# A convolutional layer with windowed linear attention: new orders of the engines' work, and an image loaded straight into its padded tile

## The chip, the cores and the metric

The kernel runs on one core of a Trainium2 chip. Its engines work side by side and meet only at semaphores: TensorE (PE in the rows) multiplies matrices into PSUM, VectorE (DVE), ScalarE (ACT) and GpSimd (POOL) work on elements, SyncE (SP) issues the DMAs. Each engine takes its own instructions strictly in the order in which they are written. The metric is the device time of one execution in microseconds, as the median of several runs.

## What is computed

Two layers follow each other on 16 images of 256 channels and 32 x 32 pixels, all in float32. The first (group norm, softmax attention, a projection and a residual) is not touched. The second, cut to what matters here:

```python
pos = conv(x, conv_w, 3x3, padding 1, one filter per channel)
x = x + pos + conv_b
# windows of 15 x 15 pixels (zero padded at the right and lower edge), 8 heads of 32 channels
qkv = xw @ wqkv.T + bqkv
q = softplus(q / |q|); k = softplus(k / |k|)          # per head
kv = einsum('bhnd,bhne->bhde', k, v) * 32 ** -0.5
ksum = sum_n(k) + 1e-6
out = einsum('bhnd,bhde,bhn->bhne', q, kv, 1 / (q . ksum))
x = out + x
x = x + ((x @ wfc1.T + bfc1) @ wfc2.T + bfc2)
```

## The kernel before

The second layer is `layer1` (from L929). An image lies in SBUF as two tiles t of 128 channels by 1024 pixels. The loop `for_images` (L1015) goes over the images; image 0, image 1 and the last two are written out, the others run in a loop of two images. Within image b, each engine mixes three things: the q, k and v of image b, the convolution of image b+1, and the end (attention, residual, MLP) of image b-1.

**TensorE** takes its products from the list `PRODUCTS1` (L919): `("kv", u)` are the keys and values of a pair of token tiles (there are nine tiles, so ("kv", 4) has one), `("q", t)` the queries, `("norm", t)` the sums of squares of q, `("den", t)` and `("num", t)` the denominator and numerator of attention of the image before, `("state", u)` the products of K and V of this image, and `("mlp", m)` the product with the matrix that fc1 and fc2 are folded into. All go to three PSUM slots in turn (`Slots`), so a product waits until the one three places before it has been read out. Products with x in front are sums of three terms (upper and lower halves of a split number), each a matmul of 512 columns (`product`, L1071).

**The chain of K.** VectorE adds the bias while it copies k and v out of PSUM (`add_bias`, L1378). ScalarE squares all of K (`k_square`, L1265), VectorE sums per head (`k_norms`, L1403), ScalarE takes the inverse root (`k_rnorm`, L1271), VectorE refines and applies it (`k_normalise`, L1412), ScalarE applies softplus (`k_softplus`, L1277, two passes over 2304 columns). The products "state" wait for that, and VectorE masks them into tables (`tables`, L1429).

**The chain of Q.** ScalarE copies and squares q (`q_parts`, L1228), takes the logarithm of the sums (`q_ln_norm`, L1242), GpSimd clamps it (`clamp_q`, L1563), ScalarE exponentiates (`q_rnorm`, L1251), GpSimd multiplies (`normalise_q`, L1570), ScalarE applies softplus (`q_softplus`, L1256).

**The end of the image before.** ScalarE makes the reciprocal of "den" (`reciprocal`, L1283), VectorE multiplies "num" with it (`weighted`, L1453), GpSimd adds the windowed image x1w (`add_attention`, L1575) and counts `x2_ready`, ScalarE makes the upper half (`upper_x2`, L1294) and GpSimd the lower (`lower_x2`, L1586, which counts `x2_l_ready`); "mlp" waits for both lower halves. VectorE adds bias and residual (`finish`, L1460), ScalarE puts the result back from windows to pixels (`reorder`, L1298), and SyncE stores it.

**The convolution of the next image.** SyncE loads the image to `y_in` (L1035), ScalarE copies it into the padded tile `y_pad` (`pad`, L1199) and starts the sum in the PSUM tile `conv` (`begin_conv`, L1206); VectorE adds eight taps one after the other (`convolve`, L1360). ScalarE then orders the pixels into windows, into one of two tiles x1w, and makes the upper half (`upper_x1`, L1215); GpSimd makes the lower half (`lower_x1`, L1581), which counts `x1_l_ready`. The products "kv" and "q" of an image wait for both. `upper_x1` of image b+1 writes the tile x1w that `add_attention` in image b reads, and so waits:

```python
act.wait_ge(tapped[t], 8 * (b + 1))
if needed(CT * (b - 1)):
    act.wait_ge(x2_ready, CT * (b - 1))
```

Called for image b+1, this is a wait for both `add_attention` that run in image b. GpSimd's order in an image is short:

```python
clamp_q(b, 0); clamp_q(b, 1); normalise_q(b, 0)
add_attention(sl, 1 - p, 0); add_attention(sl, 1 - p, 1)
lower_x2(b, 0); lower_x2(b, 1); normalise_q(b, 1)
lower_x1(b + 1, 1 - p, 0); lower_x1(b + 1, 1 - p, 1)
```

## Time and profile before

| | us |
|---|---|
| median of 3 runs | 3013.3 (3012.98 to 3013.32) |
| the profiled execution | 3013.95 |
| its span, first to last instruction | 3012.2 |
| of which the second layer, from its first instruction at 2083.3 | 929 |
| TensorE busy, of the span | 2654.4 (88%) |
| ScalarE busy | 1937.8 (64%) |
| VectorE busy | 1916.4 (64%) |
| GpSimd busy | 1856.7 (62%) |

The shares cover both layers, which have different limits. What a change in the second layer is worth has to be read from stretches behind 2083 us, and there from single images: who waits for whom, and which chain leads from one image to the next. In the forty slices of the page TensorE is mostly 80 to 90% busy there, and its granted clock is below full in most of them.

### The profile page before, as it was taken

What the parts mean: (1) busy time and instruction counts of PE and PEld (TensorE: products, weight loads), DVE (VectorE), ACT (ScalarE), POOL (GpSimd) and SP (SyncE); (2) the same over time, 40 slices, a digit from 0 to 9 for tenths busy, and PEclk for the clock granted to TensorE, in tenths of its full rate; (3) what the DMA queues carried; (4) which work ended last, traced back from release to release, by engine and by line L of the source; (5) the groups of instructions that cost most, each with busy time, mean ns of one, the idle gap of its engine ahead of it and who ended that gap; (6) DMA issues with size and microseconds to landing.
All of it is one profiled execution on the core that took longest, in us unless ns stands there. A gap on an engine that the chain in (4) does not pass through costs nothing. (4 is left out here: it accounts for less than half of the span.)

```text
span 3012.2 us, 36894 instructions
## 1 busy us (share of the span) xinstructions
PE 2654.4 (88%) x12136; PEld 2111.9 (70%) x12136; DVE 1916.4 (64%) x2013; ACT 1937.8 (64%) x2104; POOL 1856.7 (62%) x810
## 2 busy tenths in 40 slices
PE   4999999999999999999999999995698988989897
PEld 3777777777777777777777777774476777777676
DVE  3655646556465564655646556453788898888983
ACT  3666666666666666666666666663467677676764
POOL 2677677776777767777677776775235344453444
PEclk8999999999999999999999999997798989989899
DMA  3124222242222422224222242222010111101100
GB/s 98 43 65 111 70 63 70 64 110 70 63 70 65 109 70 63 70 60 114 70 63 70 61 112 70 49 70 83 15 43 29 42 42 42 42 28 42 42 29 29
DMA packets 56128, 189.35 MB, mean 63 GB/s; under 512 B 8083, under 2 KB 10390, under 8 KB 56086
## 3 DMA queue, kind: packets, MB, share of 16 engines
q1 hardware_dynamic: 56086, 188.80, 23.2%
q8 instruction: 25, 0.41, 0.1%
q14 instruction: 17, 0.14, 0.0%
HBM read 54.55 MB, written 33.55 MB: 29 GB/s over the span
## 5 line engine op out<-in xcount | busy, mean ns | idle before, releaser
L812 POOL TENSOR_TENSOR p_l<-p_f,p_u 128x1024 fp32r<-128x1024 f32 x512 | 1222.2, 2399 | 571.0 <-ACT p_u L531 568.8
L526 ACT ACTIVATE p_f<-slot 128x1024 f32<-128x1024 f32 x512 | 524.6, 1025 | 474.7 <-PE slot L379 471.4
L646 DVE TENSOR_REDUCE neg_max<-slot 128x1 f32<-128x1024 f32 x512 | 598.1, 1214 | 133.6 <-PE slot L352 132.9
L531 ACT CAST p_u<-p_f 128x1024 fp32r<-128x1024 f32 x512 | 537.6, 1050 | 16.2
L352 PE MATMUL slot<-key,qry 128*128 128x512 f32 x1024 | 315.7, 411 | 84.2 <-DVE yt L679 27.0
L398 PE MATMUL av<-p_l,v_on 128*128 128x512 f32 x1024 | 332.2, 406 | 43.4 <-POOL p_l L812 42.5
L377 PE MATMUL slot<-qry,key 128*128 128x512 f32 x1024 | 328.3, 402 | 14.8 <-DVEq L717 11.0
L393 PE MATMUL av<-p_u,v_on 128*128 128x512 f32 x1024 | 332.7, 406 | 5.2 <-DVE o_n L664 5.2
L1567 POOL TENSOR_SCALAR q_w<-q_w 128x1024 f32<-128x1024 f32 x32 | 88.4, 2765 | 403.0 <-ACT q_w L1247 403.0
L395 PE MATMUL av<-p_u,v_lo 128*128 128x512 f32 x1024 | 327.5, 401 | 0.0
L379 PE MATMUL slot<-qry,key 128*128 128x512 f32 x1024 | 321.9, 395 | 0.0
L352 PEld LDWEIGHTS slot<-key,qry 128*128 128x128 f32 x1024 | 183.4, 190 | 176.3 <-ACT p_f L526 39.0
L1373 DVE SCALAR_TENSOR_TENSOR conv<-y_pad,tap,conv 128x1024 f32<-128x1024 f32 x224 | 288.1, 1286 | 16.0 <-ACT conv L1212 11.2
L398 PEld LDWEIGHTS av<-p_l,v_on 128*128 128x128 f32 x1024 | 190.8, 191 | 110.1 <-POOL p_l L812 67.6
L377 PEld LDWEIGHTS slot<-qry,key 128*128 128x128 f32 x1024 | 191.8, 191 | 62.5 <-DVEq L717 11.6
L395 PEld LDWEIGHTS av<-p_u,v_lo 128*128 128x128 f32 x1024 | 195.7, 191 | 46.3
L379 PEld LDWEIGHTS slot<-qry,key 128*128 128x128 f32 x1024 | 194.7, 190 | 46.7
L393 PEld LDWEIGHTS av<-p_u,v_on 128*128 128x128 f32 x1024 | 183.6, 190 | 54.5 <-issue 10.1
L1144 PE MATMUL slot<-v,k_w 128*128 128x130 f32 x512 | 92.3, 347 | 117.5 <-ACT k_w L1281 117.5
L504 ACT ACTIVATE qk_u<-slot,vecs 128x1024 fp32r<-128x1024 f32 x64 | 71.4, 1116 | 170.2 <-PE slot L304 170.2
L664 DVE COPY o_n<-av 64x1024 f32<-64x1024 f32 x64 | 77.9, 1217 | 158.4 <-PE av L398 158.0
L1144 PEld LDWEIGHTS slot<-v,k_w 128*128 128x128 f32 x512 | 86.8, 257 | 120.9 <-ACT k_w L1281 119.6
(172 smaller groups left out, 5018.6 us busy)
## 6 DMA issues: line engine op xcount, KB each, us to landing
qry<-qk_u SPq DMA_DIRECT2D x128, 256.0 KB, 4.8
key<-qk_u SPq DMA_DIRECT2D x128, 256.0 KB, 4.7
xt<-in_x SPq DMA_DIRECT2D x16, 1024.0 KB, 7.0
yt<-in_x SPq DMA_DIRECT2D x16, 1024.0 KB, 4.9
key<-qk_l SPq DMA_DIRECT2D x64, 256.0 KB, 5.0
qry<-qk_l SPq DMA_DIRECT2D x64, 256.0 KB, 4.5
layer_out<-yt SPq DMA_DIRECT2D x16, 1024.0 KB, 4.8
y_in<-layer_out SPq DMA_DIRECT2D x16, 1024.0 KB, 4.9
```

The lines of the kernel that those rows point to most:

```text
L352: mm = nc.tensor.matmul(out[:, n], qry1[:, h % HEADS0, i * P:(i + 1) * P], key1[:, h % HEADS0, n], start=True, stop=True)
L377: nc.tensor.matmul(out[:, n], key1[:, h, jj], qry1[:, h, n], start=True, stop=False)
L379: mm = nc.tensor.matmul(out[:, n], key2[:, s, jj], qry2[:, s, n], start=False, stop=True)
L393: nc.tensor.matmul(av[:, n], upper, p_u[:, r, n], start=(j == 0), stop=False)
L395: nc.tensor.matmul(av[:, n], lower, p_u[:, r, n], start=False, stop=False)
L398: mm = nc.tensor.matmul(av[:, n], upper, p_l[:, r, n], start=False, stop=(j == JT - 1))
L526: nc.scalar.activation(p_f[:, g % WHOLE_RING, :], src[:], ACT.Exp, scale=SCALE).then_inc(it.free, 1)
L531: nc.scalar.copy(p_u[:, g % RING, :], p_f[:, g % WHOLE_RING, :]).then_inc(p_u_ready, 1)
L646: nc.vector.tensor_reduce(neg_max[:, i:i + 1], src[:], AX.X, ALU.max, negate=True).then_inc(it.free, 1)
L812: nc.gpsimd.tensor_tensor(p_l[:, g % RING, :], p_f[:, g % WHOLE_RING, :], p_u[:, g % RING, :].bitcast(F32), ALU.subtract).then_inc(p_l_rea ...
L1144: mm = nc.tensor.matmul(o[:, at_:at_ + P + 2], k_w[:, n, t * P:(t + 1) * P], v, start=(i == 0), stop=(i == len(mine) - 1))
L1373: nc.vector.scalar_tensor_tensor(out=image_view(to), in0=y_pad[:, t, dy:dy + SIDE, dx:dx + SIDE], scalar=tap[:, t, 3 * dy + dx:3 * dy + dx ...
```

## The change

1. **Orders.** `PRODUCTS1` has all five "kv" first, then "q", then "den" ahead of "norm". ScalarE, VectorE and GpSimd each get a new order within an image. VectorE's first two taps of tile 0 are done one image earlier.
2. **The bias of k and v** becomes a matmul: `kvb_rows` holds its upper and lower halves in rows of a tile, `row_pick` has ones in two rows, and each token tile starts with one more matmul of 512 columns. Reading PSUM out is a plain copy, which ScalarE does for tiles 1 and 3 and VectorE for 0, 2 and 4 (`copy_kv`).
3. **The residual of the MLP** becomes part of its matrix (the identity is added once, at the start), and `finish` is gone; ScalarE's `reorder` reads PSUM and adds the bias. `reciprocal` now waits for `x2_l_ready` instead of `out_ready`.
4. **The load** goes straight into the padded tile, one DMA for each t, in rows of 32 pixels; `y_in` and `pad` are gone. It waits until the eight taps of that tile are done.

```diff
-PRODUCTS1 = [("kv", 0), ("kv", 1), ("q", 0), ("kv", 2), ("kv", 3), ("q", 1), ("kv", 4), ("norm", 0),
-             ("den", 0), ("norm", 1), ("den", 1), ("num", 0), ("num", 1), ("state", 0), ("state", 1),
+PRODUCTS1 = [("kv", 0), ("kv", 1), ("kv", 2), ("kv", 3), ("kv", 4), ("q", 0), ("q", 1), ("den", 0), ("den", 1),
+             ("norm", 0), ("num", 0), ("norm", 1), ("num", 1), ("state", 0), ("state", 1),
...
-                if needed(CT * b):
-                    sp.wait_ge(centred, CT * b)
-                sp.dma_start(y_in[:], coming).then_inc(y_loaded, DMA)
+                for t in range(CT):
+                    if needed(8 * b):
+                        sp.wait_ge(tapped[t], 8 * b)
+                    sp.dma_start(y_pad[:, t, 1:SIDE + 1, 1:SIDE + 1], image_view(coming[:, t, :])).then_inc(y_loaded[t], DMA)
...
+            sp.wait_ge(framed, 1)
             load(0)
...
+                    nc.tensor.matmul(o[0:tokens, i * HALF:(i + 1) * HALF], row_pick[:, 0:tokens], kvb_rows[:],
+                                     start=True, stop=False)
...
+            def copy_kv(sl, b, u):
+
+                it = sl["kv", u]
+                act.wait_ge(it.full, it.filled)
...
+                for i, (n, (_, _, tokens)) in enumerate(list(enumerate(TILES))[2 * u:2 * u + 2]):
+                    at_ = i * HALF
+                    nc.scalar.copy(k_in[0:tokens, n, :], src[0:tokens, at_:at_ + C]).then_inc(k_added, 1)
+                    nc.scalar.copy(
+                        v1[0:tokens, n, :, 0:P],
+                        src[0:tokens, at_ + C:at_ + 2 * C].rearrange("p (t d) -> p t d", t=CT)).then_inc(
+                            it.free if i else v_added, 1)
...
-                for image_, windows in orders(res[:, m, :], x2[:, m, :]):
-                    nc.scalar.copy(image_, windows).then_inc(out_ready, 1)
+                for image_, windows in orders(res[:, m, :], it.tile[:]):
+                    nc.scalar.activation(image_, windows, ACT.Identity, bias=mlp_bias[:, m:m + 1]).then_inc(out_ready, 1)
...
                 if sl is not None:
-                    it = sl["kv", (NT - 1) // 2]
-                    act.wait_ge(it.free, it.filled)
+                    it = sl["q", 1]
+                    act.wait_ge(it.full, it.filled)
...
+            begin_conv(1, 0)
...
             def image(b, p, sl, first=False, last=False, nearly=False):
-                if not last:
-                    pad(b + 1, 0)
-                    pad(b + 1, 1)
-                    begin_conv(b + 1, 0)
+                copy_kv(sl, b, 1)
+                copy_kv(sl, b, 3)
+                k_square(sl, b)
                 q_parts(sl, b, 0)
+                k_rnorm(b)
                 q_parts(sl, b, 1)
-                k_square(sl, b)
+                if not first:
+                    reciprocal(sl, b, 0)
+                    reciprocal(sl, b, 1)
+                q_ln_norm(sl, b, 0)
                 if not last:
                     begin_conv(b + 1, 1)
-                q_ln_norm(sl, b, 0)
-                if not first:
-                    reciprocal(sl, b, 0)
+                k_softplus(b)
                 q_ln_norm(sl, b, 1)
...
-                add_bias(sl, b, 4)
+                copy_kv(sl, 4)
+                if not last:
+                    convolve(b + 1, 0, (5,))
+                k_norms(b)
                 if not last:
                     convolve(b + 1, 0, (6, 7))
-                k_norms(b)
-                split_v(sl, b)
-                if not last:
-                    convolve(b + 1, 1, (0, 1))
                 k_normalise(b)
                 if not first:
                     weighted(sl, b, 0)
+                split_v(sl, b)
+                if not first:
                     weighted(sl, b, 1)
                 if not last:
-                    convolve(b + 1, 1, range(2, 8))
+                    convolve(b + 1, 1, range(8))
```

ScalarE in the middle of an image, before. Lines L1279 and L1281 are the softplus of K, L1296 the upper halves x2_u, L1221 the first copy of the next image into windows; `tapped`, `x2_ready` and the like are the semaphores waited for.

```order
L1254 ACTIVATE q_w<-q_w,unlift 128x1024 [waits l1_q_clamped]
L1289 ACTIVATE x<-slot_1 128x1024 [waits l1_out_ready,slot1_full1]
L1292 ACTIVATE x<-x 128x1024 [waits slot1_free1]
...
L1279 ACTIVATE k_w<-k_w 128x2304 [waits l1_k_rn]
L1281 ACTIVATE k_w<-k_w 128x2304 [waits l1_k_step]
L1296 CAST x_u<-x 128x1024 [waits l1_x2_ready] x2
L1258 ACTIVATE q_w<-q_w 128x1024 [waits l1_q_n]
L1263 ACTIVATE q_s<-q_w 128x1024 [waits slot1_full2,l1_q_exp]
L1254 ACTIVATE q_w<-q_w,unlift 128x1024 [waits l1_q_clamped]
L1221 COPY x1wa<-x 128x450 [waits l1_x2_ready,l1_tapped0]
```

The same place after. L1262 is `q_ln_norm` (t = 0, later t = 1), L1211 `begin_conv`, L1297 and L1299 the softplus of K, L1314 an upper half x2_u, L1269 `q_rnorm`, L1220 and L1225 `upper_x1`.

```order
L1262 ACTIVATE q_w<-slot_0,tiny 128x1024 [waits slot1_full0]
L1211 ACTIVATE conv<-y_pad,vecs,centre 128x1024 [waits l1_q_ln,l1_y_loaded1,l1_tapped0]
L1297 ACTIVATE k_w<-k_w 128x2304 [waits l1_k_rn]
L1299 ACTIVATE k_w<-k_w 128x2304 [waits l1_k_step]
L1262 ACTIVATE q_w<-slot_2,tiny 128x1024 [waits slot1_full2]
L1314 CAST x_u<-x 128x1024 [waits l1_q_ln,l1_x2_ready]
L1269 ACTIVATE q_w<-q_w,unlift 128x1024 [waits l1_q_clamped]
L1220 COPY x1wb<-x 128x450 [waits l1_x2_ready,l1_tapped0]
...
L1225 CAST x_u<-x1wb 128x1024 [waits slot1_full0,l1_ordered]
L1314 CAST x_u<-x 128x1024 [waits l1_x2_ready]
L1269 ACTIVATE q_w<-q_w,unlift 128x1024 [waits l1_q_clamped]
```

The first logarithm of q has moved behind both reciprocals (L1307 and L1310, ahead of these rows), and the first copy into windows, with its wait for `x2_ready`, has moved from behind both x2_u to between them.

GpSimd in an image, before. L1567 is the clamp, L1573 the multiplication of q, L1579 `add_attention`, L1588 `lower_x2`, L1583 `lower_x1`.

```order
L1567 TENSOR_SCALAR q_w<-q_w 128x1024 [waits l1_q_ln] x2
L1573 TENSOR_TENSOR q_w<-q_f,q_w 128x1024 [waits l1_q_rn]
L1579 TENSOR_TENSOR x<-x1wb,x 128x1024 [waits slot1_free2]
L1579 TENSOR_TENSOR x<-x1wb,x 128x1024 [waits slot1_free0]
L1588 TENSOR_TENSOR x_l<-x,x_u 128x1024 [waits l1_x2_u_ready] x2
L1573 TENSOR_TENSOR q_w<-q_f,q_w 128x1024 [waits l1_q_rn]
L1583 TENSOR_TENSOR x_l<-x1wb,x_u 128x1024 [waits l1_x1_u_ready] x2
```

GpSimd in an image, after. L1590 is the clamp, L1602 `add_attention`, L1611 `lower_x2`, L1596 the multiplication of q, L1606 `lower_x1`.

```order
L1590 TENSOR_SCALAR q_w<-q_w 128x1024 [waits l1_q_ln]
L1602 TENSOR_TENSOR x<-x1wb,x 128x1024 [waits slot1_free1]
L1611 TENSOR_TENSOR x_l<-x,x_u 128x1024 [waits l1_x2_u_ready]
L1590 TENSOR_SCALAR q_w<-q_w 128x1024 [waits l1_q_ln]
L1602 TENSOR_TENSOR x<-x1wb,x 128x1024 [waits slot1_free0]
L1596 TENSOR_TENSOR q_w<-q_f,q_w 128x1024 [waits l1_q_rn]
L1611 TENSOR_TENSOR x_l<-x,x_u 128x1024 [waits l1_x2_u_ready]
L1606 TENSOR_TENSOR x_l<-x1wb,x_u 128x1024 [waits l1_x1_u_ready]
L1596 TENSOR_TENSOR q_w<-q_f,q_w 128x1024 [waits l1_q_rn]
L1606 TENSOR_TENSOR x_l<-x1wb,x_u 128x1024 [waits l1_x1_u_ready]
```

The second clamp has moved behind the first `add_attention` and the first `lower_x2`, and `lower_x2` and `lower_x1` of the two tiles no longer stand together.

## Rows read from the trace of the kernel before

**Rows 1.** Who waited for whom, 2174 to 2926 us: us in total, times, longest
```profile
PE slot L1144 <- ACT k_w L1281: 97.8, 14, 7.0
```

**Rows 2.** The chain that ended last, in time: start us, us, what, count
```profile
2914.54 4.67 POOL x_l L1588 x2
...
2919.25 5.86 PE slot L1074 x24
2925.11 1.56 PE slot L1144 x14
2926.67 18.14 PE slot L1074 x78
2944.81 1.72 PE slot L1126 x4
2946.53 2.67 PE slot L1159 x20
...
2978.02 11.20 PE slot L1159 x80
```

**Rows 3.** Timeline of POOL, one image: start us, us, engine line, operation, count [idle before]
```profile
2521.51 2.77 POOL L1567 TENSOR_SCALAR q_w<-q_w 128x1024 f32<-128x1024 f32 x1 [24.95 <-ACT q_w L1247]
2524.82 2.77 POOL L1567 TENSOR_SCALAR q_w<-q_w 128x1024 f32<-128x1024 f32 x1 [0.54 <-ACT q_w L1247]
2527.55 2.35 POOL L1573 TENSOR_TENSOR q_w<-q_f,q_w 128x1024 f32<-128x1024 f32 x1
2534.12 4.69 POOL L1579 TENSOR_TENSOR x<-x1wa,x 128x1024 f32<-128x1024 f32 x2 [4.22 <-DVE x L1458]
2538.75 4.71 POOL L1588 TENSOR_TENSOR x_l<-x,x_u 128x1024 fp32r<-128x1024 f32 x2
2543.40 2.43 POOL L1573 TENSOR_TENSOR q_w<-q_f,q_w 128x1024 f32<-128x1024 f32 x1
2545.77 4.80 POOL L1583 TENSOR_TENSOR x_l<-x1wa,x_u 128x1024 fp32r<-128x1024 f32 x2
```

**Rows 4.** Timeline of ACT, the same image
```profile
2519.08 1.21 ACT L1212 ACTIVATE conv<-y_in,vecs,centre 128x1024 f32<-128x1024 f32 x1 [0.31 <-DVE x L1373]
2520.22 1.09 ACT L1247 ACTIVATE q_w<-slot,tiny 128x1024 f32<-128x1024 f32 x1
2521.51 1.03 ACT L1289 ACTIVATE x<-slot 128x1024 f32<-128x1024 f32 x1 [0.19 <-ACT q_w L1247]
...
2523.53 1.10 ACT L1247 ACTIVATE q_w<-slot,tiny 128x1024 f32<-128x1024 f32 x1
...
2532.67 2.12 ACT L1279 ACTIVATE k_w<-k_w 128x2304 f32<-128x2304 f32 x1 [4.17 <-DVEq L1427]
...
2536.86 1.03 ACT L1296 CAST x_u<-x 128x1024 fp32r<-128x1024 f32 x1
...
2542.88 1.44 ACT L1221 COPY x1wa<-x 128x450 f32<-128x450 f32 x5
...
2545.32 1.45 ACT L1221 COPY x1wa<-x 128x450 f32<-128x450 f32 x5
```

**Rows 5.** Timeline of DVE, the last image, the chain of K
```profile
2947.90 2.55 DVE L1407 TENSOR_REDUCE ksq<-k_w 128x72 f32<-128x2304 f32 x1 [2.30 <-ACT k_w L1269]
...
2953.13 0.52 DVE L1415 TENSOR_TENSOR knw<-krn,ksq 128x72 f32<-128x72 f32 x1 [1.03 <-ACT krn L1275]
...
2957.23 1.22 DVE L1458 TENSOR_TENSOR x<-slot,x 128x1024 f32<-128x1024 f32 x1 [0.22 <-DVEq L1427]
```

**Rows 6.** Timeline of PE, the first products of image 0 and of image 1
```profile
2121.53 0.74 PE L1074 MATMUL slot<-w_u,x_u 128*113 128x512 f32 x1 [9.26 <-POOL x_l L1583]
...
2173.80 0.49 PE L1074 MATMUL slot<-w_u,x_u 128*113 128x512 f32 x1 [2.03 <-POOL x_l L1583]
```

**Rows 7.** Busy time by stretch: PE, PEld, DVE, ACT, POOL (instructions), PEclk, DMA, GB/s
```profile
2121.00:2127.00 6.00, 5.47 (x13) 4.05 (x14) 0.00 (x1) 1.16 (x1) 0.38 (x1) 0.50 0.00 0
```

**Rows 8.** DMA issues of the page: operation, engine, count, KB each, us to landing
```profile
y_in<-layer_out SPq DMA_DIRECT2D x16, 1024.0 KB, 4.9
```

More of the change, by code:

```diff
@@ L1022, in for_images @@
             before = U0 + U + (B // 2 - 2) * 2 * U
-            image(B - 2, 0, Slots(slots, products1(False), before))
+            image(B - 2, 0, Slots(slots, products1(False), before), nearly=True)
             image(B - 1, 1, Slots(slots, products1(False), before + U), last=True)
@@ L1057, in _, with image @@
             load(1)
-            def image(b, p, sl, first=False, last=False):
+            def image(b, p, sl, first=False, last=False, nearly=False):
                 if not isinstance(b, int) or b + 2 < B:
@@ L1070, in _, with product @@
         def _(pe):
-            def product(o, left, right):
+            def product(o, left, right, begun=False):
                 terms = [(l, r) for (lu, ll), (ru, rl) in zip(left, right) for l, r in ((lu, ru), (lu, rl), (ll, ru))]
                 for n, (l, r) in enumerate(terms):
-                    mm = nc.tensor.matmul(o, l, r, start=(n == 0), stop=(n == len(terms) - 1))
+                    mm = nc.tensor.matmul(o, l, r, start=(n == 0 and not begun), stop=(n == len(terms) - 1))
                 return mm
@@ L1173, in mlp, with image @@
                 mm.then_inc(to.full, 1)
-            def image(b, p, sl, first=False, last=False):
+            def image(b, p, sl, first=False, last=False, nearly=False):
                 for what, i in products1(first):
@@ L1266, in k_square @@
                 act.wait_ge(k_added, NT * (b + 1))
+                for u in (1, 3):
+                    it = sl["kv", u]
+                    act.wait_ge(it.free, it.filled)
                 if needed(9 * b):
@@ L1309, in _ @@
             act.wait_ge(centre_made, 1)
-            act.wait_ge(framed, 1)
-            for t in range(CT):
-                pad(0, t)
             for t in range(CT):
@@ L1458, in weighted @@
                 nc.vector.tensor_tensor(x2[:, t, :], it.tile[:], x2[:, t, :], ALU.mult).then_inc(it.free, 1)
-            def finish(sl, images, m):
-                it = sl["mlp", m]
-                dve.wait_ge(it.full, it.filled)
-                src = it.tile
-                nc.vector.scalar_tensor_tensor(out=x2[:, m, :], in0=src[:], scalar=mlp_bias[:, m:m + 1], in1=x2[:, m, :],
-                                               op0=ALU.add, op1=ALU.add).then_inc(it.free, 1)
             dve.wait_ge(vectors_in, 2 * DMA)
@@ L1477, in _ @@
             dve.wait_ge(mlp_made, 1)
+            dve.wait_ge(consts, 1)
+            for m in range(CT):
+                nc.vector.tensor_tensor(early[m][:, m * P:(m + 1) * P], early[m][:, m * P:(m + 1) * P], ident[:],
+                                        ALU.add).then_inc(mlp_made, 1)
+            dve.wait_ge(mlp_made, 3)
             for m in range(CT):
@@ L1508, in image @@
                     weighted(sl, b, 0)
+                split_v(sl, b)
+                if not first:
                     weighted(sl, b, 1)
                 if not last:
-                    convolve(b + 1, 1, range(2, 8))
+                    convolve(b + 1, 1, range(8))
                 tables(sl, b, 0)
                 tables(sl, b, 1)
-                if not first:
-                    finish(sl, b, 0)
-                    finish(sl, b, 1)
+                if not last and not nearly:
+                    convolve(b + 2, 0, (0, 1))
                 tables(sl, b, 2)
@@ L1520, in _ @@
                 weighted(tail_slots, B, t)
-            for m in range(CT):
-                finish(tail_slots, B, m)
         @block.gpsimd
@@ L1592, in _, with image @@
                 lower_x1(0, 0, t)
-            def image(b, p, sl, first=False, last=False):
+            def image(b, p, sl, first=False, last=False, nearly=False):
                 clamp_q(b, 0)
+                if not first:
+                    add_attention(sl, 1 - p, 0)
+                    lower_x2(b, 0)
                 clamp_q(b, 1)
+                if not first:
+                    add_attention(sl, 1 - p, 1)
                 normalise_q(b, 0)
                 if not first:
-                    add_attention(sl, 1 - p, 0)
-                    add_attention(sl, 1 - p, 1)
-                    lower_x2(b, 0)
                     lower_x2(b, 1)
+                if not last:
+                    lower_x1(b + 1, 1 - p, 0)
                 normalise_q(b, 1)
                 if not last:
-                    lower_x1(b + 1, 1 - p, 0)
                     lower_x1(b + 1, 1 - p, 1)
```

93 lines of the change are left out of this document (52 added, 41 removed).

## The prediction

> **What bounds the kernel now.** Only the second layer changes, so I read its steady images alone. The list of waits comes first: between 2174 and 2926 us TensorE waits 14 times, 97.8 us in all, for ScalarE's softplus of K [rows 1]. That is 7.0 us in each image and looks like the thing to remove. The chain that ended last says otherwise, and a reader should put it beside the waits. It runs from the key, value and query products (78 matmuls in 18.14 us, so 0.2326 us each) over norm (1.72), den (2.67) and ScalarE into POOL's queue, through that queue to x2_l, and only then to the two MLP products (5.86), the third state (1.56) and the next image's products [rows 2]. K's softplus is not on it. POOL's own timeline shows why: from the first clamp at 2521.51 to the last lower_x1 at 2550.57 it has 24.3 us of work and only 0.54 and 4.22 us of holes [rows 3]. Image b+1 cannot start before that queue has run out. So an image costs the time from its first product to the first clamp, plus 24.3 us, plus POOL's holes. Its period now is (2926.67 - 2173.80) / 14 = 53.78 us [rows 2, 6].
>
> **The change, walked through one image.** Zero is the start of ("kv", 0) in an image between 1 and 14. A result is seen on another engine some 0.2 us after it ends.
>
> TensorE. Nine bias matmuls of the same width come on top: 9 x 0.2326 = 2.1 us. The five kv tiles now stand first: 63 matmuls, done at 14.65. The 24 of q end at 20.2, den 0 and 1 at 22.9 and 25.6, norm 0 at 27.3, num 0 at 30.1 (2.8: 11.20 us are four such products), norm 1 at 31.8, num 1 at 34.7 [rows 2]. All slots that these need are free by then, since ScalarE copies tiles 1 and 3 and VectorE 0, 2 and 4.
>
> The chain of K. VectorE has the last k_in at 15.3; the square takes 2.1 (half of the 4.19 from 2532.67 to 2536.86), the reduction and the clamp 2.6, two taps 2.6 and the normalising 4.1 (2953.13 to 2957.23), which gives 26.8 [rows 4, 5]. So K itself is early, as the change means it to be.
>
> ScalarE, however, is in order. After the square come q_parts 0, the small k_rnorm at 20.6 and q_parts 1, to 23.5, then both reciprocals. Each is 2.02 (2521.51 to 2523.53), and the second waits for den 1 and ends at 25.8 + 2.0 = 27.8. q_ln_norm 0 is 1.29 long and is seen by POOL at 29.1 [rows 4]. Before, POOL began 53.78 - 29.1 - 0.2 = 24.5 us into the image (the period less its queue and the hand-over) [rows 3]. The new order puts the first clamp 4.6 us later. Then begin_conv (1.14) to 30.25, k_softplus (4.19) to 34.4, q_ln_norm 1 to 35.7, upper_x2 0 seen at 37.0 [rows 4].
>
> POOL's queue, which is now mixed: clamp 0 from 29.1 to 31.8 (2.73 each), add_attention 0 to 34.2 (2.32 each), then lower_x2 0 waits for upper_x2 0 until 37.0: a hole of 2.8. lower_x2 0 ends at 39.3, clamp 1 at 42.0, add_attention 1 at 44.35. normalise_q 0 ends at 46.7 [rows 3].
>
> Here lies the worst new wait. ScalarE's next instruction after q_rnorm 0, at 37.7, is upper_x1 of the next image. It overwrites the x1w tile that both add_attentions read and waits for x2_ready of both, so until 44.6. Queued behind it stand upper_x2 1, q_rnorm 1 and the second upper_x1; TensorE and POOL wait for them. upper_x1 0 takes 2.44 (2542.88 to 2545.32) to 47.0, upper_x2 1 is seen at 48.25, and lower_x2 1 can run only then, a second hole of 1.55 us, to 50.6. After it lower_x1 0, normalise_q 1 and lower_x1 1 (2.40, 2.37, 2.40) end at 57.8 [rows 3, 4]. By 49.0 + 2.44 = 51.5 the last upper_x1 is done, in time.
>
> TensorE again. The states start at 34.75, with no wait left for K, and are done by about 39.5. The MLP products need both lower_x2 and start at 50.7: the wait of 7.0 is not gone, it has become one of 11 us further on. At full clock they and the third state take 5.86 + 1.5, so the next kv 0 could start at 58.0, level with POOL's 57.9 [rows 2, 3].
>
> The clock. After an idle stretch of 9.26 us TensorE came back at a granted clock of 0.50, its 1.2 GHz level, and started 13 matmuls in 5.47 us, 0.42 each in place of 0.23 [rows 6, 7]. An idle stretch of 11 us should do the same to the MLP products. Bounds: no low clock, 0; all of those 5.3 us low, 2.5 us lost. I take 2.0, nearer to the row than to nothing. That gives a period of about 59.8 us, 6.0 more than 53.78; without the clock 57.9, 4.1 more.
>
> What is removed or moved at no price: the two pads (2.0 us of ScalarE) and the finishes of VectorE (2.6) leave engines that have idle time; eight copies of 256 columns go to ScalarE before 14.9, where it waits for q anyway; the residual is in the matrix m; the bias is in the products. If that cover were gone, they would cost their own length, up to 3 us an image.
>
> **The load.** Each image now comes in two DMAs of 4096 rows of 128 bytes. The first is released at 23 us into image b and wanted at 51.5, the second at 47 and wanted at 90: windows of 28 and 43 us. The nearest row moves twice the bytes in 4.9 us, in rows of 4 KB [rows 8]. A lower bound is half of it, 2.5. For an upper bound I let a short row cost as much as one of 4 KB: 4096 are 16 times the 256 of that transfer, 78 us. I take some 5 to 15, since a row of 4 KB is mostly bytes: hidden. The Trainium skill, DMA: Bandwidth & Descriptors, section Specifications, says that a transfer reaches line rate only from 512 bytes on, and this speaks against the change. By its measured table (section Bandwidth) a packet costs at least some 10.5 ns, an estimate of 2.7 us for 256 packets on each of 16 engines; no row here shows it. By that page too the load is hidden and the sum the same; its 512-byte rule is what keeps rival E in the list.
>
> **Ends.** The start: the load now waits for the zeroed frame and the weights stand behind it, and three small VectorE operations on the bias row are added; 0 to 8 us, I take 2. Image 0 has no attention of an earlier image, so none of the new waits: its POOL queue ends at about 47.2 by the same walk, against 2173.80 - 2121.53 = 52.3, so -5 [rows 6]. The last image: no begin_conv and no upper_x1; x2_l is ready at 47.9, the MLP ends at 55.6 with a low clock, the third state at 57.1, and the tail starts at 59.6 in place of 2978.02 - 2926.67 = 51.4, so +8; the tail loses one VectorE pass, -1.5 [rows 2].
>
> Sum: 2 - 5 + 14 x 6.0 + 8 - 1.5 = +87.5. The profiled execution took 3013.95 us (span 3012.2), 0.65 above the median of 3013.3. I forecast 3101 - 1 = 3100.
>
> **The rivals.**
> A. The forecast, around 3100.
> B. The same waits, but TensorE's clock stays up in the MLP products: 14 x 4.1 + 2 - 5 + 5 - 1.5 = +58, 3071. Against it: idle stretches of 7 and 9 us were followed by a low clock before.
> C. As meant: the 7.0 us on K vanish and nothing follows. Period 53.78 - 7.0 - 0.5 + 2.1 = 48.4, -80 in all with the ends, 2933. This needs POOL's first clamp by 48.4 - 24.4 = 24.0 us into an image, where den 1 alone ends at 25.6. For it: the wait is real [rows 1]. Against it: the chain [rows 2].
> D. Not slower: POOL's queue runs without holes. The mechanism is its place behind q_ln_norm 0; the price is 29.1 + 24.3 + 0.1 = 53.5 us, equal to now, so 3010 to 3016. It decides if the first clamp starts within 29.4 us and neither lower_x2 waits. For it: VectorE may be quicker with K. Against it: ScalarE's order alone sets both holes, and K has 3.4 us of slack there.
> E. The load comes late. If short rows cost what long ones do, two loads an image take 156 us and the kernel goes past 4000; at 35 us a load begin_conv comes some 7 us late and the time is 3013 + 88 + 14 x 7 = 3200. The first load decides from 28 us on. Against it: the 4.9 us of twice the bytes [rows 8].
>
> **How the numbers follow.** A 0.60, B 0.18, C 0.06, D 0.06, E 0.04, and 0.06 for a smaller loss than B (holes half as long, some 3040). A walk of this kind may be off by 1 us an image, 14 us. The range goes from 3040 (the smaller loss) to 3124 (A with 2.5 for the clock and its error) and leaves out C, D, E and half of the smaller loss, 0.19. This kernel's runs agree within 0.02%, and about 0.2%, 6 us, is what a measurement can tell from no change. Faster: C and a little of D, 0.08. Same: the rest of D, 0.04. Slower 0.88.
>
> **What would show it.** In the profile after: the wait of TensorE on K gone and one of about 11 us on x2_l in its place, the first clamp 29 us into an image, two holes in POOL's queue (2.8 and 1.6), ScalarE idle about 7 us before upper_x1 0 with the second add_attention as its releaser, a granted clock of 0.5 around the MLP products, periods near 60 us. The prediction is wrong if POOL's first clamp comes at 24 us, if begin_conv waits for DMA, or if TensorE does not wait for x2_l.

## The result, and the profile after

The changed kernel takes 3103.8 us (median of 4 runs, 3102.4 to 3105.4) against 3013.3 in the same comparison: a ratio of 1.030, 95% interval 1.0282 to 1.0318, so 90 us slower. The profiled span is 3100.6 us, 88.4 more than before. By stretches, read from the first product of an image (the matmul with the bias, L1117):

| | before | after | difference |
|---|---|---|---|
| image 0 starts at | 2121.53 | 2119.92 | -1.6 |
| image 0, to the start of image 1 | 52.27 | 46.09 | -6.2 |
| images 1 to 14, each | 53.76 | 59.96 | 14 x 6.20 = +86.8 |
| image 15 and the tail | 85.8 | 95.2 | +9.4 |

Image 1 starts at 2166.01 and image 15 at 3005.42, which gives (3005.42 - 2166.01) / 14 = 59.96. Before, the first product of image 15 starts at 2926.43; the prediction counted from 2926.67, where the chain in [rows 2] meets that image, and so has 53.78. The loss is made in the steady images.

Who waited for whom after, 2174 to 3000 us (us in total, times, longest). This answers to [rows 1]:

```profile
POOL q_w L1590 <- ACT q_w L1262: 442.2, 14, 32.2
PE slot L1078 <- POOL x_l L1611: 157.2, 14, 11.3
...
ACT x1wa L1220 <- POOL x L1602: 45.7, 7, 6.5
ACT x1wb L1220 <- POOL x L1602: 45.6, 7, 6.5
POOL x_l L1611 <- ACT x_u L1314: 42.0, 28, 1.7
```

The wait for K is gone. In its place TensorE waits 11.2 us in each image for `lower_x2` (L1611), and two waits stand there that before did not have: ScalarE 6.5 us in each image ahead of the windows of the next image (L1220), for the additions of GpSimd, and GpSimd twice for an upper half x2_u.

GpSimd's timeline in one image, which answers to [rows 3]; the image starts at 2467.39:

```profile
2496.61 2.76 POOL L1590 TENSOR_SCALAR q_w<-q_w 128x1024 f32<-128x1024 f32 x1 [31.07 <-ACT q_w L1262]
2499.34 3.31 POOL L1602 TENSOR_TENSOR x<-x1wb,x 128x1024 f32<-128x1024 f32 x1
2504.39 2.36 POOL L1611 TENSOR_TENSOR x_l<-x,x_u 128x1024 fp32r<-128x1024 f32 x1 [1.74 <-ACT x_u L1314]
2506.72 2.77 POOL L1590 TENSOR_SCALAR q_w<-q_w 128x1024 f32<-128x1024 f32 x1
2509.45 2.34 POOL L1602 TENSOR_TENSOR x<-x1wb,x 128x1024 f32<-128x1024 f32 x1
2511.76 2.36 POOL L1596 TENSOR_TENSOR q_w<-q_f,q_w 128x1024 f32<-128x1024 f32 x1
2515.44 2.36 POOL L1611 TENSOR_TENSOR x_l<-x,x_u 128x1024 fp32r<-128x1024 f32 x1 [1.32 <-ACT x_u L1314]
```

The first clamp comes 29.2 us into the image, 4.9 later than before: there it stands at 2521.51 [rows 3], and the first product of that image at 2497.25, so 24.3 us. And the queue has two holes. ScalarE beside it, which answers to [rows 4]:

```profile
2503.27 1.05 ACT L1314 CAST x_u<-x 128x1024 fp32r<-128x1024 f32 x1 [0.18 <-ACT q_w L1262]
2504.22 1.14 ACT L1269 ACTIVATE q_w<-q_w,unlift 128x1024 f32<-128x1024 f32 x1
2511.89 1.45 ACT L1220 COPY x1wb<-x 128x450 f32<-128x450 f32 x5 [6.52 <-POOL x L1602]
2513.37 1.04 ACT L1225 CAST x_u<-x1wb 128x1024 fp32r<-128x1024 f32 x1
2514.32 1.04 ACT L1314 CAST x_u<-x 128x1024 fp32r<-128x1024 f32 x1
```

TensorE, by the chain of work that ended last (start, us, what, count), two images in a row; the MLP's 24 matmuls took 5.86 us in [rows 2]:

```profile
2517.93 8.42 PE slot L1078 x24
...
2578.09 7.45 PE slot L1078 x24
```

Behind the idle stretch they take 7.45 and 8.42 us in turn. The busy time by stretch (PE, PEld, DVE, ACT, POOL with instructions, then PEclk), which answers to [rows 7], has the reason: the granted clock is 0.50 in the stretch in which the MLP begins, the level of 1.2 GHz, and back at 0.99 behind it.

```profile
2507.00:2517.90 10.90, 0.00 (x0) 0.00 (x0) 10.46 (x12) 5.95 (x14) 9.58 (x5) 0.64 0.29 37
2517.90:2523.50 5.60, 5.57 (x13) 4.42 (x14) 2.58 (x2) 4.13 (x5) 5.60 (x3) 0.50 0.26 23
2523.50:2527.70 4.20, 4.20 (x27) 3.62 (x26) 0.00 (x0) 3.97 (x8) 1.33 (x1) 0.99 0.00 0
```

The load, from the list of DMA issues, in place of [rows 8]:

```profile
y_pad<-layer_out SPq DMA_DIRECT2D x32, 512.0 KB, 5.4
```

### The profile page after: what moved, and what is told of

Its sections match the earlier page's. It is cut to its first block and busy times, and to the rows that moved or that the text cites. A ratio compares the mean times of both kernels' runs of the same rounds, so it can differ in the third digit from the quotient of the medians.

```text
span 3100.6 us, 37237 instructions
## 1 busy us (share of the span) xinstructions
PE 2687.3 (87%) x12280; PEld 2131.2 (69%) x12280; DVE 1787.6 (58%) x1858; ACT 1956.3 (63%) x2200; POOL 1871.9 (60%) x815
## 5 line engine op out<-in xcount | busy, mean ns | idle before, releaser
L1590 POOL TENSOR_SCALAR q_w<-q_w 128x1024 f32<-128x1024 f32 x32 | 89.9, 2809 | 504.1 <-ACT q_w L1262 504.1
L1078 PE MATMUL slot<-x_u,m_u 128*128 128x512 f32 x128 | 67.8, 530 | 175.0 <-POOL x_l L1611 175.0
L1078 PEld LDWEIGHTS slot<-x_u,m_u 128*128 128x128 f32 x128 | 32.7, 256 | 185.6 <-issue 137.2
```

Source lines behind the costliest of these rows:

```text
L1078: mm = nc.tensor.matmul(o, l, r, start=(n == 0 and not begun), stop=(n == len(terms) - 1))
```

## The experiments

The theory: GpSimd's queue sets the period; it starts late because ScalarE has both reciprocals ahead of its first logarithm of q, and it gets holes because ScalarE's upper halves come late, one of them behind a wait for both additions. TensorE pays once more by its clock. The first rivals: the position of that logarithm is the whole cause; or a new part of the change costs the time, not the orders.

### Upper half ahead of the windows

```diff
                 q_rnorm(b, 0)
+                if not first:
+                    upper_x2(b, 1)
                 if not last:
                     upper_x1(b + 1, 1 - p, sl, 0)
-                if not first:
-                    upper_x2(b, 1)
```

> The changed kernel with one swap in ScalarE's order: upper_x2 1 stands ahead of upper_x1 0, as before the change. Theory (the wait for both add_attentions holds up upper_x2 1 and so lower_x2 1): the second hole in GpSimd's queue (1.3 us) goes, lower_x2 1 starts 1.3 us earlier, and the MLP, the third state and GpSimd's last two pieces with it; 14 images x 1.3 = 18 us, 3086 us. Rival (the queue of GpSimd is full anyway and that hole costs nothing): 3104 us, no change.

Measured: 3080.2 us (3078.4 to 3081.0), ratio to before 1.0219 (1.0202 to 1.0236). It gives back 24 us. GpSimd's second hole is gone (the multiplication of q runs straight into `lower_x2`), and TensorE waits less. GpSimd's timeline:

```profile
2506.80 2.37 POOL L1596 TENSOR_TENSOR q_w<-q_f,q_w 128x1024 f32<-128x1024 f32 x1
2509.11 2.38 POOL L1611 TENSOR_TENSOR x_l<-x,x_u 128x1024 fp32r<-128x1024 f32 x1
```

TensorE's timeline, the first matmul of the MLP:

```profile
2511.62 0.79 PE L1078 MATMUL slot<-x_u,m_u 128*128 128x512 f32 x1 [9.93 <-POOL x_l L1611]
```

9.93 in place of 11.2 us is the hole of 1.3. The other 0.3 an image is clock, since the MLP then takes some 7.6 us in most images (8.4 and 8.0 in the first two) in place of 7.9.

### TensorE kept busy ahead of the MLP

Forty matmuls of 512 columns on weights, into the slot that the MLP then overwrites; they compute nothing that is used.

```diff
+                if m == 0:
+                    for i in range(FILLERS):
+                        nc.tensor.matmul(o[:, halves[i % 2]], w_u[:, 0, 0:P], w_u[:, 1, 0:HALF], start=True, stop=True)
+                pe.wait_ge(x2_l_ready, CT * images)
```

The wait for x2_l stood at the head of `mlp` and now stands behind the fillers.

> The changed kernel with 40 matmuls that compute nothing needed, issued into the slot of mlp 0 before TensorE waits for x2_l: some 9.3 us of work in the 11.3 us that it stood idle. They do no work of the computation and are overwritten. Theory (the idle stretch lets the granted clock fall to 0.5 and the MLP products pay for it): the 24 MLP matmuls take 5.6 us instead of 7.5 to 8.4, GpSimd's queue then ends at the same moment as the third state, and an image takes 2.2 us less: 14 x 2.2 = 31, and some 4 in the last image and the tail, 3069 us, granted clock near 1.00 in the steady images. Rival (the clock costs nothing, since GpSimd's queue ends late anyway): 3104 us.

Measured: 3075.4 us (3074.8 to 3075.9), ratio 1.0204 (1.0187 to 1.0221). Work that is thrown away makes the kernel 28 us faster. That is less than expected, and TensorE's timeline shows where the rest is. The fillers leave 2.2 us of idle time, behind which most MLPs run at the full clock (first matmul 0.50 us, 24 in 5.86), but four in fourteen don't: those at 2395, 2627 and 2917 begin with a matmul of 0.79 or 0.80 us, and the one at 2220 takes 7.40 us for its 24. TensorE's timeline, three of the images:

```profile
2336.99 0.50 PE L1079 MATMUL slot<-x_u,m_u 128*128 128x512 f32 x1 [2.12 <-POOL x_l L1615]
...
2394.74 0.80 PE L1079 MATMUL slot<-x_u,m_u 128*128 128x512 f32 x1 [2.25 <-POOL x_l L1615]
...
2453.96 0.50 PE L1079 MATMUL slot<-x_u,m_u 128*128 128x512 f32 x1 [2.15 <-POOL x_l L1615]
```

From one row to the next are 57.75 us, and 59.22 where the clock was low.

### The logarithm of q ahead of the reciprocals

```diff
-... ("q", 1), ("den", 0), ("den", 1), ("norm", 0), ("num", 0), ("norm", 1), ...
+... ("q", 1), ("norm", 0), ("den", 0), ("den", 1), ("num", 0), ("norm", 1), ...
```

```diff
                 q_parts(sl, b, 1)
+                q_ln_norm(sl, b, 0)
                 if not first:
                     reciprocal(sl, b, 0)
                     reciprocal(sl, b, 1)
-                q_ln_norm(sl, b, 0)
```

> The changed kernel with norm 0 ahead of den 0 on TensorE and q_ln_norm 0 ahead of both reciprocals on ScalarE. Theory (what sets the rest of GpSimd's queue is not its first clamp but upper_x2 0, which stands on ScalarE behind both reciprocals, begin_conv and K's softplus): the first clamp comes 4.3 us earlier, 25 us into an image, the hole before lower_x2 0 grows from 1.7 to about 6 us, and the time stays within 6 us of 3104; den 1 comes 1.7 us later, which may cost 0.4 us an image, 3109. Rival (the late first clamp alone makes the change slow): 4.3 us an image less, 3104 - 60 = 3044 us.

Measured: 3110.4 us (3108.2 to 3110.5), ratio 1.032 (1.0303 to 1.0337): no gain. The 6 us above the changed kernel lie within what the two intervals leave open. GpSimd does start on the clamp earlier, 24.4 us into the image that starts at 2471.63, but it then waits for the numerator, both operations get longer beside VectorE, and `lower_x2` still waits for the upper half that ScalarE makes behind K's softplus. GpSimd's timeline:

```profile
2496.06 4.64 POOL L1590 TENSOR_SCALAR q_w<-q_w 128x1024 f32<-128x1024 f32 x1 [27.51 <-ACT q_w L1262]
2503.34 3.55 POOL L1602 TENSOR_TENSOR x<-x1wb,x 128x1024 f32<-128x1024 f32 x1 [2.64 <-DVE x L1477]
2508.98 2.37 POOL L1611 TENSOR_TENSOR x_l<-x,x_u 128x1024 fp32r<-128x1024 f32 x1 [2.09 <-ACT x_u L1314]
```

`lower_x2` starts 37.35 us into the image, and 37.0 before this edit. So the late first clamp is not a cause by itself: ScalarE's upper half sets what follows, and `den` and `num` stand too late for the additions too. An earlier clamp only helps with something to do behind it, as before, where the multiplication of q stood there.

### Without the nine bias matmuls

The bias of k and v is left out of the computation; all else is as changed.

> The changed kernel without the nine bias matmuls: the bias of k and v is left out of the computation. Theory (TensorE's key products head the chain that sets the period, so every matmul there counts in full): 9 x 0.2326 = 2.1 us an image, 15 images, 3104 - 31 = 3073 us. Rival (TensorE waits 11 us an image further on and absorbs it): 3104 us.

Measured: 3073.5 us (3071.9 to 3074.0), ratio 1.0196 (1.0179 to 1.0213). The matmuls cost 30 us, 1.9 an image of the 2.1 that they last.

### The direct load alone, on the kernel before

```diff
-                sp.dma_start(y_in[:], coming).then_inc(y_loaded, DMA)
+                for t in range(CT):
...
+                    sp.dma_start(y_pad[:, t, 1:SIDE + 1, 1:SIDE + 1], image_view(coming[:, t, :])).then_inc(y_loaded[t], DMA)
```

> The kernel before with one part of the change alone: the image comes straight into the padded tile in rows of 128 bytes, y_in and the two pads are gone. Theory (the load is hidden, and the pads stood where ScalarE waits for TensorE): 3013 us, at most 8 us more from the start of the layer, where the load now waits for the zeroed frame. Rival (rows of 128 bytes come late and hold up begin_conv): each microsecond of it up to 14 times, 3030 us or more; the trace would show ScalarE waiting for the DMA.

Measured: 3012.8 us (3011.5 to 3016.7), ratio 0.9993 (0.9983 to 1.0003). The load and the loss of the two plain copies change nothing that can be measured: ScalarE was not what an image waited for there.

### The new parts in the orders of before

> The changed kernel with every engine's order as before the change: the bias matmuls, the residual in the MLP's matrix, reorder out of PSUM and the direct load stay (VectorE copies all five tiles). Theory (the parts cost only what the bias matmuls add ahead of the first clamp, 2.1 us an image, less one VectorE pass in the tail): 3013 + 15 x 2.1 - 1.5 = 3043 us, so 60 of the 90 us lost are the orders' and 30 the bias matmuls'. Rival (the parts are harmless, the loss is all the orders'): 3013 us. Rival (the parts carry the loss): 3100 us.

Measured: 3058.5 us (3054.6 to 3061.5), ratio 1.0142 (1.0125 to 1.0159). The orders alone are thus 3103.8 - 3058.5 = 45 us of the loss, and the parts 45. (The copies of k and v that ScalarE had taken over count as order here: VectorE does all five tiles again.) The parts cost 15 us more than I had expected. The wait of TensorE for K is back at 7.0 us an image. What is new stands at the start of nearly every image, here in TensorE's timeline (images 1, 4 and 15):

```profile
2172.63 0.77 PE L1117 MATMUL slot<-kvb_rows,row_pick 128*113 128x512 f32 x1 [2.60 <-POOL x_l L1598]
...
2343.53 0.48 PE L1117 MATMUL slot<-kvb_rows,row_pick 128*113 128x512 f32 x1 [0.68 <-ACTq L1322]
...
2965.60 0.46 PE L1117 MATMUL slot<-kvb_rows,row_pick 128*113 128x512 f32 x1 [0.76 <-ACTq L1322]
```

The period is (2965.60 - 2172.63) / 14 = 56.64 us, 2.9 above the one before: 2.1 by the bias, and the rest, some 0.7, I put down to this, that the slot of the MLP is now given back by ScalarE, at the end of its own queue, and no longer by VectorE's `finish`. I had looked at `finish` as work saved and not at who frees the slot. Taking the bias matmuls out of this kernel tells the two apart (again the bias of k and v is not computed).

> The kernel with the new parts and the orders of before (e5_old_orders), less the nine bias matmuls of an image (so the bias of k and v is left out of the computation). In e5_old_orders the period from image 1 to image 15 is (2965.60 - 2172.63) / 14 = 56.64 us, against 53.78 before. My reading of the 2.86: nine matmuls of 0.233 us are 2.1, and 0.6 to 0.76 is the wait of the first product of the next image for the slot that ScalarE, no longer VectorE, reads last. Theory: the matmuls lie wholly on the path, so 16 times 2.1 = 34 us go, and about 3025 us are left, 10 to 12 us above the kernel before, which are the reading of the MLP's slot by ScalarE. Rival: the product with the bias is covered by the wait for K behind it, whose end is set elsewhere; then the time stays near 3058 us.

Measured: 3023.1 us (3022.2 to 3026.8), ratio 1.0035 (1.0021 to 1.0049). The bias matmuls are 35 us here, their whole length, and 11 us are left for the slot: the wait for ACTq of 0.7 us remains. TensorE's timeline, the first product of an image:

```profile
2499.05 0.49 PE L1078 MATMUL slot<-w_u,x_u 128*113 128x512 f32 x1 [0.69 <-ACTq L1320]
```

No run gives that slot back to VectorE with the rest unchanged, so this last part rests on the wait and on the direct load costing nothing (3012.8 us).

### Orders built round GpSimd's queue

If that queue sets the period, an order that fills it from early on should win. All parts of the change stay; q comes first, and each logarithm, clamp and exponential of q stands before K or beside it.

```diff
-PRODUCTS1 = [("kv", 0), ("kv", 1), ("kv", 2), ("kv", 3), ("kv", 4), ("q", 0), ("q", 1), ("den", 0), ("den", 1),
-             ("norm", 0), ("num", 0), ("norm", 1), ("num", 1), ("state", 0), ("state", 1),
+PRODUCTS1 = [("q", 0), ("q", 1), ("kv", 0), ("norm", 0), ("kv", 1), ("kv", 2), ("kv", 3), ("kv", 4), ("norm", 1),
+             ("den", 0), ("den", 1), ("num", 0), ("num", 1), ("state", 0), ("state", 1),
```
GpSimd's order in an image is then

```python
clamp_q(b, 0); normalise_q(b, 0); clamp_q(b, 1); normalise_q(b, 1)
add_attention(sl, 1 - p, 0); add_attention(sl, 1 - p, 1)
lower_x2(b, 0); lower_x2(b, 1)
lower_x1(b + 1, 1 - p, 0); lower_x1(b + 1, 1 - p, 1)
```

and ScalarE makes both upper halves x2_u before the windows.

> An order built around GpSimd's queue, with all the parts of the change: q 0, q 1, kv 0, norm 0 and the other kv first on TensorE, so the first clamp comes about 12 us into an image instead of 29, both q multiplications are done before the attention of the image before, both upper_x2 stand ahead of upper_x1, and VectorE's taps fill its gaps. Theory (the period is the first clamp plus GpSimd's 24.3 us plus its holes, or TensorE's 48 us, or the chain of K, whichever is longest; here K: kv 4 at 22, softplus done at 39, then states, MLP and the third state, 11.8): 51 us an image, 3104 - 14 x 8.7 = 2982 us. Rival (the loss is in the parts, or another queue takes over at once): 3013 us or more.

Measured: 3001.4 us (3000.5 to 3006.6), ratio 0.9948 (0.9932 to 0.9965): 102 us faster than the changed kernel and somewhat faster than the one before. Next, the same with the bias added by VectorE while it copies, as before the change, and without the matmuls. VectorE then copies all five tiles, and its taps are spread anew:

> The order of the kernel above without the bias matmuls: VectorE adds the bias while it copies k and v out of PSUM, all five tiles, as before the change. Theory (the nine matmuls stand ahead of K's chain and count in full, while VectorE has gaps there): K's softplus is done 2 to 3 us earlier, 49 us an image, about 2953 us. Rival (VectorE, now with 46 us of work in an image of 49, becomes the bound): 2985 us or more.

Measured: 2971.7 us (2968.9 to 2976.3), ratio 0.985 (0.9834 to 0.9867). Both are about 19 us slower than expected. The rows of the second show a delay that I took for the reason: the states don't start when K is ready, at 2512.69, but when VectorE has split the last tile of v, and the split and GpSimd's additions lengthen each other. VectorE's timeline, the split:

```profile
2511.47 2.77 DVE L1410 TENSOR_TENSOR v_cut<-v,cut_mask 128x1300 f32<-128x1300 f32 x1
```

GpSimd's timeline, the two additions of the same image:

```profile
2510.51 5.94 POOL L1598 TENSOR_TENSOR x<-x1wa,x 128x1024 f32<-128x1024 f32 x2
```

TensorE's timeline, the first matmuls of its states, which run slowly behind 4 us of idle time (the granted clock over them is 0.50; at the full clock they take 2.05 us):

```profile
2514.34 3.80 PE L1148 MATMUL slot<-v,k_w 128*128 128x130 f32 x16 [4.05 <-issue]
```

### The split of v moved to where GpSimd is idle

```diff
                 copy_kv(sl, 4)
+                split_v(sl, b)
                 k_norms(b)
...
                     weighted(sl, b, 1)
-                split_v(sl, b)
...
                 k_rnorm(b)
+                q_rnorm(b, 1)
                 if not first:
                     reciprocal(sl, b, 1)
-                q_rnorm(b, 1)
```

VectorE's taps of tile 1 beside the split each moved one place back: one now stands behind `k_norms` and none ahead of it, and the next came behind `weighted`.

> f2_orders with two things moved: the split of v's last tile (1300 elements, two operands in SBUF) to right behind the last copy of k and v, where GpSimd is idle, and ScalarE's q_rnorm of tile 1 ahead of its second reciprocal. In the trace of f2_orders the products state start at 2514.34, 1.7 us after the softplus of K is done at 2512.69, because they wait for that split (2511.47 to 2514.24); GpSimd's two additions take 5.94 instead of 4.7 us beside it and start at 2510.51, 0.7 after weighted 0. Theory: states start 1.6 us earlier, lower_x2 ends 1.9 us earlier, and each of 15 images gets 1.5 to 1.9 us shorter: 2971.7 - 15 x 1.7 = 2946 us (2942 to 2952). Rival: ScalarE's tail of the image sets the period, since upper_x1, the softplus of q and reorder follow one another without a gap behind upper_x2 1; it starts 1.9 us earlier all the same, unless VectorE's taps of tile 1, of which one more now stands behind, end later and hold upper_x1 back: then under 0.5 us an image, 2965 us.

Measured: 2964.1 us (2958.0 to 2966.3), ratio 0.9831 (0.9815 to 0.9847): 8 us gained of 26 expected, near the rival's number, but not for the rival's reason. All that was moved did come earlier: the split takes 1.51 us, the additions 4.69 for two, and the states begin 0.06 us after K's softplus ends. TensorE's timeline, images at 2359 and at 2409:

```profile
2351.11 3.71 PE L1148 MATMUL slot<-v,k_w 128*128 128x130 f32 x16 [2.54 <-ACT k_w L1294]
...
2358.35 0.49 PE L1078 MATMUL slot<-x_u,m_u 128*128 128x512 f32 x1 [1.07 <-POOL x_l L1605]
...
2400.82 2.05 PE L1148 MATMUL slot<-v,k_w 128*128 128x130 f32 x16 [2.45 <-ACT k_w L1294]
...
2408.06 0.50 PE L1078 MATMUL slot<-x_u,m_u 128*128 128x512 f32 x1 [2.73 <-POOL x_l L1605]
```

and the busy time in the stretches of these two MLPs (the last three numbers are PEclk, DMA share, GB/s):

```profile
2358.35:2364.00 5.65, 5.65 (x24) 4.61 (x25) 4.47 (x5) 5.59 (x10) 4.62 (x2) 1.00 0.76 85
2408.00:2415.20 7.20, 7.14 (x24) 5.71 (x25) 4.48 (x6) 6.84 (x12) 4.64 (x2) 0.76 0.62 71
```

While the states ran slowly (16 in 3.7 us) they filled the time until x2_l, and the MLP kept its clock: 49.7 us an image, 1.3 less than the 51.0 of the run before. Once they ran at the full clock (2.05) they left a hole of 2.73 us, the clock fell, the MLP took 7.4 us for its 24 matmuls in place of 5.85, and an image took 51.2, as nearly all after it. So the clock fell once in nearly every image, at the states in the first images and at the MLP in the later ones, where it costs the image more. The hole ahead of the states is much the same in both, 2.54 and 2.45 us; why the clock fell behind it in one and not in the other stays open.

### The third state into the hole

```diff
-             ("mlp", 0), ("mlp", 1), ("state", 2)]
+             ("state", 2), ("mlp", 0), ("mlp", 1)]
```
```diff
                 tables(sl, b, 1)
+                tables(sl, b, 2)
                 if not last and not nearly:
                     convolve(b + 2, 0, (0, 1))
-                tables(sl, b, 2)
```

> f3_orders with the third product state ahead of the MLP instead of behind it, and its masking on VectorE ahead of the two early taps. In f3_orders the period of images 2 to 6 is 49.8 us (2187.82 to 2386.21 in four) and from then on 51.2: there the states run at the full clock (16 of them in 2.05 us, against 3.83), end at 2507.7, PE stands 2.73 us before lower_x2 is done at 2510.3, the clock is granted at 0.70 in the stretch behind, and the MLP's 24 matmuls take 7.2 instead of 5.7 us. Theory: the third state (1.9 us of matmuls) fills that hole, 0.8 us of idle is left, the MLP stays at the full clock and ends at 2516.1, and the first product of q of the next image follows at once, 3.2 us earlier than at 2519.3; ScalarE, whose last reorder ends at 2520.6, gives up 1.7 of them at most. So 1.7 to 3.2 us an image, 15 x 2.2 = 33: 2964.1 - 33 = 2931 us (2916 to 2940). Rival: ScalarE works without a gap from its first upper_x2 at 2503.33 to 2520.6 and then waits only 1.7 us; if the rest is set by it and by the copies of k and v on VectorE behind the taps, then the period goes back to the 49.8 us of the first images and no further: 2964 - 12 = 2952 us.

Measured: 2932.4 us (2931.1 to 2933.0), ratio to before 0.9727 (0.9711 to 0.9743), 32 us below the last one. There is no hole left ahead of the MLP, and it has the full clock in every image but the tail's: 24 matmuls in 5.84 or 5.85 us. TensorE's timeline, the first states, the end of the third one and the first matmul of the MLP:

```profile
2494.11 3.42 PE L1148 MATMUL slot<-v,k_w 128*128 128x130 f32 x16 [2.46 <-ACT k_w L1294]
...
2500.56 1.28 PE L1148 MATMUL slot<-v_cut,k_w 128*128 128x130 f32 x10
2501.59 0.48 PE L1078 MATMUL slot<-x_u,m_u 128*128 128x512 f32 x1
```

Busy time in the stretch of the first states, in that of the last ones and in that of the MLP (PEclk is the third number from the end):

```profile
2494.10:2497.60 3.50, 3.49 (x18) 3.49 (x19) 3.39 (x4) 2.05 (x3) 3.50 (x3) 0.57 0.00 0
2498.00:2502.00 4.00, 4.00 (x36) 3.96 (x36) 3.72 (x6) 3.94 (x12) 4.00 (x3) 1.00 0.27 43
2502.00:2508.00 6.00, 6.00 (x28) 4.82 (x27) 5.49 (x8) 5.85 (x10) 3.98 (x2) 1.00 0.58 59
```

The clock still falls, but ahead of the states (3.42 us for 16 in place of 2.05), as in the first images of the run before. The period is mostly 48.2 us, 3.0 below 51.2. By the rows some 1.5 of it is the MLP's clock and 1.5 the length of the third state, which now lies in time that was idle; this is an estimate (7.4 - 5.85, and 51.2 - 1.5 - 48.2), since no run has one without the other. This version beats the kernel before by 82 us and the changed one by 171. It keeps from the change the direct load and the residual in the matrix, and drops the bias matmuls.

## Why the prediction held, and where it was off

Forecast 3100, measured 3103.8. The sum by its own terms, predicted and measured: start +2 and -1.6; image 0 -5 and -6.2; an image 6.0 and 6.20; last image and tail +6.5 and +9.4; all +87.5 and +88.4. The ends miss by up to 3.6 us each and partly cancel.

- **The walk through an image.** Predicted and measured, from the image's first product: first clamp 29.1 and 29.2; `lower_x2` 0 starts 37.0 and 37.0; `lower_x2` 1 starts 48.25 and 48.05; the MLP 50.7 and 50.5; GpSimd's queue ends 57.8 and 57.4. The idle time of TensorE ahead of the MLP was to be 11 and is 11.2.
- **The holes of GpSimd.** The second was to be 1.55 and is 1.3. The first was put at 2.8 and is 1.74: the end of it was right, its beginning not, since `add_attention` 0 lasts 3.31 and not 2.32 us beside VectorE's split of v. That term was mis-sized by 1.0, at no price, because `upper_x2` 0 sets the end.
- **What the sum books to the first clamp.** The prediction counts an image as first clamp, 24.3 us of work and holes, and by that most of the 6.0 us is the clamp that comes 4.6 later. The sum came out, but that step of its reasoning did not hold: with the clamp back at 24.4 us nothing was gained, since longer holes and longer operations take it up. What holds `lower_x2` 0 is ScalarE's `upper_x2` 0, and what holds `lower_x2` 1 is the wait for the second addition; the walk has both.
- **Before, two chains ended together.** "K's softplus is not on it" is true of the one chain that ended last. In the steady images before, the MLP waited for x2_l in only 5 of 14, at most 0.7 us. In the others TensorE came to it straight from the states, which had waited 7.0 us for K and then ran at the low clock (0.50 in the stretch 2482.90 to 2486.70). Who waited for whom before, 2174 to 2926 us, and TensorE's timeline:

```profile
PE slot L1074 <- POOL x_l L1588: 2.6, 5, 0.7
```

```profile
2482.89 3.83 PE L1144 MATMUL slot<-v,k_w 128*128 128x130 f32 x16 [7.01 <-ACT k_w L1281]
```

- **ScalarE's wait.** Predicted from 37.7 to 44.6, 6.9 us, with the second addition as its releaser; measured 6.5. Moving one upper half out from behind it gave 24 us, where the hole alone would give 15 x 1.3 = 20.
- **The clock.** 2.0 us predicted. The MLP takes (7.45 + 8.42) / 2 = 7.9 in place of 5.86, so 2.1. The run with fillers confirms it by time: 28 us, without the four images in which the clock fell all the same. Rival B, the clock stays up, falls. The states had the low clock before (16 in 3.83 us) and have the full one after (2.05), so the fall has moved from them to the MLP; this the prediction doesn't say, and the mean granted clock hardly changes, 0.955 before and 0.949 after.
- **The bias.** 2.1 an image as a full cost; 1.9 measured here and 2.2 in the old orders.
- **The load.** Between 5 and 15 us predicted and hidden; it lands in 5.4 and is hidden. Rival E falls, and alone it changes the time by -0.07% (-0.17 to +0.03). The 512-byte rule of the Trainium skill, DMA: Bandwidth & Descriptors, section Specifications, agrees in direction: half the bytes in rows of 128 bytes take 5.4 us, all of them in rows of 4 KB took 4.9 [rows 8]. It does not decide anything, with windows of 28 us.
- **What was left out.** "Leave engines that have idle time" priced the removed `finish` at nothing. Under the orders of before, handing the MLP's slot to ScalarE costs 0.7 us an image (11 us in the run without bias). In the changed order it is inside the period by the walk, so the total did not show it.
- **Rival C, as meant**, gives 2933 and asks for the first clamp by 24.0 us. The clamp at 24.4 gained nothing in the changed kernel, so the condition is at best not enough. The last version reaches 2932, with other orders, without the bias matmuls and without a hole ahead of the MLP; that the numbers agree is chance. **Rival D** made the first clamp decide; the run with the logarithm first shows that it doesn't alone, since the additions behind it wait for `num`.

## What to carry to other kernels

The longest wait of the busiest engine is not yet what a step costs: follow the chain from one image to the next and find the in-order queue that it runs through without a gap, then order the others by what that queue needs next. An instruction that waits for work two steps away must not stand ahead of short ones that others wait for, and whoever frees a slot last belongs to the price of a moved read. Before bringing matmuls forward, look at the hole that they leave behind them, and put real work into it, since the clock may take back what was won.

## Seen of the hardware

- **The clock falls after short holes too.** Behind the idle stretches of 11.2 us the first matmul was slow in every image (0.79 us). With the split of v moved, the MLP took 7.4 us behind 2.72 to 2.75 us in all nine images (granted clock 0.76 in the stretch shown), 1.5 us lost, and 5.87 behind 2.65 us in one; behind 1.07 us the clock was 1.00. Before the change, one MLP behind 2.63 us took 5.86. With the fillers it fell behind 2.16 to 2.25 us in four images and not in the ten others, at 2.12 to 2.22. So the length of the hole alone does not decide; why stays open.
- **VectorE and GpSimd lengthen each other.** The split of v (two operands in SBUF) takes 1.51 us alone and 2.77 beside GpSimd's additions, which then take 5.94 instead of 4.69 for two; a clamp of 2.77 takes 4.64 beside the multiplication that applies K's norm (L1443, also two operands in SBUF), where that one keeps its 2.56. The Trainium skill, SBUF — State Buffer, section Who interferes with whom, says that a VectorE instruction with two inputs in SBUF contends with a GpSimd instruction that reads SBUF. The trace agrees for these pairs, but not for every overlap: before the change, the split of v (L1398) ran inside the first clamp of an image, 2521.51 to 2524.28 in [rows 3], and neither got longer, 1.50 and 2.77 us. Of the operations seen here the small ones suffer most. In the timeline of VectorE before, K's chain stands beside a clamp and a multiplication of GpSimd; the last operation on 72 elements takes 2.32 us, until GpSimd's multiplication is over (2527.55 + 2.35 = 2529.90, [rows 3]):

```profile
2522.52 1.50 DVE L1398 TENSOR_TENSOR v_cut<-v,cut_mask 128x1300 f32<-128x1300 f32 x1
...
2526.98 0.65 DVE L1419 TENSOR_SCALAR knw<-knw 128x72 f32<-128x72 f32 x1
2527.67 2.32 DVE L1421 TENSOR_TENSOR knw<-knw,krn 128x72 f32<-128x72 f32 x1
```

The last two operations after, where GpSimd is idle:

```profile
2490.78 0.20 DVE L1438 TENSOR_SCALAR knw<-knw 128x72 f32<-128x72 f32 x1
2491.01 0.23 DVE L1440 TENSOR_TENSOR knw<-knw,krn 128x72 f32<-128x72 f32 x1
```

0.23 us in place of 2.32. This is a gain that the new orders do bring, 2.5 us an image in the chain of K, which was not what an image waited for.
